# The 32nd largest score found in two half-lists on VectorE instead of one full list

## The edit

Each tile's 516 scores are split into two halves, and VectorE makes `greater` (the larger of each pair) and `lesser` (the smaller), 258 wide each. The full 32 are found in `greater` by four MAX8 and three MATCH_REPLACE8 over 258; the 16 largest of `lesser` by two MAX8 and one MATCH_REPLACE8. A minimum of the two sorted lists, one of them reversed, and a maximum over its 17 elements give the 32nd largest of all. The pair for a tile is made in the middle of the search of the tile two places before it in the same lane (step 5 of 13), so `s_ready` is waited for there.

```diff
@@ -40,6 +40,9 @@
 FILL = -(2.0 ** 64)
 STEEP = 2.0 ** 62
 REMOVED = -3.0e38
+ABOVE_ALL = 3.0e38
+HALF = SK // 2
+LESSER = TOPK // 2
 PAIRS = B // 2
@@ -894,8 +897,14 @@
         qT, kT = sb2("qT", [P, S]), sb2("kT", [P, S])
         vals = sb2("vals", [P, T + 1, HV])
         scores = sb2("scores", [P, T, SK])
-        left = sb2("left", [P, SK])
-        largest = sb("largest", [P, T, TOPK])
+
+        greater, lesser = sb("greater", [P, T, HALF]), sb("lesser", [P, T, HALF])
+        left, left_lesser = sb2("left", [P, HALF]), sb2("left_lesser", [P, HALF])
+
+        largest = sb("largest", [P, T, TOPK + 1])
+
+        largest_lesser = sb("largest_lesser", [P, T, LESSER + 1])
+        joined = sb2("joined", [P, LESSER + 1])
         shift = sb("shift", [P, T, 2])
         factors = sb("factors", [P, 2])
         masked = sb2("masked", [P, SK])
@@ -916,6 +925,7 @@
         s_ps, s_copied, v_ps, v_copied = sem("s_ps"), sem("s_copied"), sem("v_ps"), sem("v_copied")
         values_ps, memory_copied = sem("values_ps"), sem("memory_copied")
         s_ready, found, shifts, dropped = sem("s_ready"), sem("found"), sem("shifts"), sem("dropped")
+        paired = sem("paired")
         subtracted, exps, expT_ps, expT_copied = sem("subtracted"), sem("exps"), sem("expT_ps"), sem("expT_copied")
         pv_done, o_copied = sem("pv_done"), sem("o_copied")
         chain = sem("chain")
@@ -1141,7 +1151,7 @@
             def head(n, u, last=False):
                 for j in range(T):
                     pool.wait_ge(found, n * T + j + 1)
-                    nc.gpsimd.tensor_tensor(shift[:, j, :], largest[:, j, 0:TOPK:TOPK - 1], factors[:, :], ALU.mult) \
+                    nc.gpsimd.tensor_tensor(shift[:, j, :], largest[:, j, 0:TOPK + 1:TOPK], factors[:, :], ALU.mult) \
                         .then_inc(shifts, 1)
                     pool.wait_ge(dropped, n * T + j + 1)
                     nc.gpsimd.tensor_tensor(masked[j % 2][:, :], scores[u][:, j, :], masked[j % 2][:, :], ALU.subtract) \
@@ -1165,46 +1175,75 @@
         @block.vector
         def _(dve):
             count, done = [0], [0, 0]
-            PASSES = 2 * (TOPK // 8) - 1
-
-            def step(n, u, j, k):
-
-
+            STEPS, BEHIND = 13, 6
+
+            def pair(n, u, j):
+
+                if j == 0:
+                    dve.wait_ge(memory_copied, n + 1)
+                    dve.sem_inc(gate["dve"], 1)
+                dve.wait_ge(s_ready, n * T + j + 1)
+                nc.vector.tensor_tensor(greater[:, j, :], scores[u][:, j, 0:HALF], scores[u][:, j, HALF:SK], ALU.max)
+                nc.vector.tensor_tensor(lesser[:, j, :], scores[u][:, j, 0:HALF], scores[u][:, j, HALF:SK], ALU.min) \
+                    .then_inc(paired, 1)
+
+            def link(lane, ins):
+
+                ins.then_inc(chain, 1)
+                count[0] += 1
+                done[lane] = count[0]
+
+            def step(n, u, j, k, last=False):
+
+
+                lane = j % 2
+                if k == 5:
+                    if j + 2 < T:
+                        pair(n, u, j + 2)
+                    elif not last:
+                        pair(n + 1, 1 - u, j + 2 - T)
+                    return
                 if k == 0:
-                    if j == 0:
-                        dve.wait_ge(memory_copied, n + 1)
-                        dve.sem_inc(gate["dve"], 1)
-                    dve.wait_ge(s_ready, n * T + j + 1)
+                    dve.wait_ge(paired, n * T + j + 1)
                     dve.sem_inc(gate["dve"], 1)
-                elif done[j % 2]:
-                    dve.wait_ge(chain, done[j % 2])
-                eight = largest[:, j, k // 2 * 8:k // 2 * 8 + 8]
-                source = left[j % 2][:, :] if k >= 2 else scores[u][:, j, :]
-                if k % 2:
-                    done_pass = nc.vector.match_replace(left[j % 2][:, :], eight, source, REMOVED)
+                elif k != 8 and done[lane]:
+                    dve.wait_ge(chain, done[lane])
+                if k < 8:
+                    k -= k > 5
+                    eight = largest[:, j, k // 2 * 8:k // 2 * 8 + 8]
+                    source = left[lane][:, :] if k >= 2 else greater[:, j, :]
+                    if k % 2:
+                        link(lane, nc.vector.match_replace(left[lane][:, :], eight, source, REMOVED))
+                    else:
+                        link(lane, nc.vector.max(eight, source))
+                elif k == 8:
+                    link(lane, nc.vector.max(largest_lesser[:, j, 1:9], lesser[:, j, :]))
+                elif k == 9:
+                    link(lane, nc.vector.match_replace(left_lesser[lane][:, :], largest_lesser[:, j, 1:9], lesser[:, j, :],
+                                                       REMOVED))
+                elif k == 10:
+                    link(lane, nc.vector.max(largest_lesser[:, j, 9:17], left_lesser[lane][:, :]))
+                elif k == 11:
+                    link(lane, nc.vector.tensor_tensor(joined[lane][:, :], largest[:, j, TOPK - LESSER - 1:TOPK],
+                                                       largest_lesser[:, j, LESSER::-1], ALU.min))
                 else:
-                    done_pass = nc.vector.max(eight, source)
-                if k == PASSES - 1:
-                    done_pass.then_inc(found, 1)
-                else:
-                    done_pass.then_inc(chain, 1)
-                    count[0] += 1
-                    done[j % 2] = count[0]
-
-            def head(n, u, first=False):
-
-
-                for k in range(T // 2 * PASSES):
-                    step(n, u, k // PASSES * 2, k % PASSES)
-                    behind = k - PASSES // 2
+                    nc.vector.tensor_reduce(largest[:, j, TOPK:TOPK + 1], joined[lane][:, :], AX.X, ALU.max) \
+                        .then_inc(found, 1)
+
+            def head(n, u, before=None, last=False):
+
+
+                for k in range(T // 2 * STEPS):
+                    step(n, u, k // STEPS * 2, k % STEPS, last)
+                    behind = k - BEHIND
                     if behind >= 0:
-                        step(n, u, behind // PASSES * 2 + 1, behind % PASSES)
-                    elif not first:
-                        step(None, 1 - u, T - 1, behind + PASSES)
+                        step(n, u, behind // STEPS * 2 + 1, behind % STEPS, last)
+                    elif before is not None:
+                        step(before, 1 - u, T - 1, behind + STEPS)
             def restart():
-                dve.wait_ge(chain, done[1])
+                dve.wait_ge(chain, count[0])
                 dve.sem_clear(chain)
                 count[0], done[0], done[1] = 0, 0, 0
@@ -1220,17 +1259,22 @@
                 last = nc.vector.memset(vals[u][0:M, T, HD:HV], 1.0)
             last.then_inc(made, 1)
             dve.wait_ge(made, 1)
-            head(0, 0, first=True)
+            nc.vector.memset(largest_lesser[:, :, 0:1], ABOVE_ALL).then_inc(chain, 1)
+            dve.wait_ge(chain, 1)
+            dve.sem_clear(chain)
+            pair(0, 0, 0)
+            pair(0, 0, 1)
+            head(0, 0)
             restart()
             with dve.Fori(0, in_loop // 4) as i:
                 for n in range(1, 5):
-                    head(i * 4 + n, n % 2)
+                    head(i * 4 + n, n % 2, i * 4 + (n - 1))
                 restart()
-            head(NH - 3, 1)
-            head(NH - 2, 0)
-            head(NH - 1, 1)
-            for k in range(PASSES - PASSES // 2, PASSES):
-                step(None, 1, T - 1, k)
+            head(NH - 3, 1, NH - 4)
+            head(NH - 2, 0, NH - 3)
+            head(NH - 1, 1, NH - 2, last=True)
+            for k in range(STEPS - BEHIND, STEPS):
+                step(NH - 1, 1, T - 1, k)
 def routed_ffn(nc, a, t, out):
```

## What the kernel has to compute

```python
scores = einsum("bhnd,bhsd->bhns", q, k) * hd ** -0.5 * scale    # s = 512 keys + 4 memory keys
scores = where(diag, neg, scores)
vk = top_k(scores, 32)[0][..., -1:]                              # 32nd largest of 516, for each query
attn = softmax(where(scores < vk, neg, scores))
out = einsum("bhns,bhsd->bhnd", attn, v)
```

## The kernel as it stood

| | |
|---|---|
| median of 3 runs | 2873.62 us (2873.55 to 2875.01) |
| the profiled execution's own span | 2873.3 us |
| VectorE busy | 2593.5 us (90%) |
| TensorE matmul busy | 2207.6 us (77%) |
| ScalarE busy | 1799.5 us (63%) |
| GpSimd busy | 1085.3 us (38%) |
| granted TensorE clock, mean | 0.956 |

### Its profile

The page is one execution under the profiler, slowest core; times in us unless marked ns, Lnnn a source line. Parts: engine busy times, 40 slices in busy tenths (PEclk is TensorE's granted clock), DMA queues, the critical chain, the costliest instruction groups (busy, mean ns, idle before and its releaser), DMA issues. The chain is left out here.

```text
span 2873.3 us, 45810 instructions
## 1 busy us (share of the span) xinstructions
PE 2207.6 (77%) x11578; PEld 1276.1 (44%) x11578; DVE 2593.5 (90%) x6472; ACT 1799.5 (63%) x3324; POOL 1085.3 (38%) x1824
## 2 busy tenths in 40 slices
PE   6884757777787877777777777787777777777687
PEld 3331324444444444444444444444444444444444
DVE  5764979999999999999999999999999999999564
ACT  3442346666666666666666666666666666666455
POOL 4541423333333333333333333333333333333243
PEclk9996879999999999999999999999999999999799
DMA  1000000000000000000000000000000000000122
GB/s 28 11 7 15 15 10 9 9 9 9 9 9 9 9 9 9 9 9 9 9 9 9 9 9 9 9 9 9 9 9 9 9 9 9 9 9 9 30 63 55
DMA packets 58184, 36.47 MB, mean 13 GB/s; under 512 B 37960, under 2 KB 48588, under 8 KB 58157
## 3 DMA queue, kind: packets, MB, share of 16 engines
q1 hardware_dynamic: 55235, 33.53, 5.0%
q0 software_dynamic: 2048, 2.10, 0.4%
q10 hardware_dynamic: 874, 0.55, 0.1%
HBM read 13.87 MB, written 2.10 MB: 6 GB/s over the span
## 5 line engine op out<-in xcount | busy, mean ns | idle before, releaser
L1147 POOL TENSOR_TENSOR c_masked<-c_scores,c_masked 128x516 f32<-128x516 f32 x512 | 655.3, 1280 | 1394.6 <-ACT c_masked L1077 1394.6
L1186 DVE MAX8 c_largest<-c_left 128x8 f32<-128x516 f32 x1536 | 1005.9, 682 | 0.1
L986 PEld LDWEIGHTS c_ps_o<-c_expT,c_vals 128*33 128x33 f32 x5120 | 543.3, 115 | 370.4 <-ACT c_expT L1087 251.5
L974 PE MATMUL c_ps_t<-ident,c_masked 128*128 128x128 f32 x2048 | 345.8, 293 | 465.1 <-ACT c_masked L1082 463.4
L986 PE MATMUL c_ps_o<-c_expT,c_vals 128*33 128x128 f32 x5120 | 693.4, 285 | 6.2 <-ACT c_expT L1087 4.8
L1184 DVE MATCH_REPLACE8 c_left<-c_largest,c_left 128x516 f32<-128x516 f32 x1024 | 695.9, 680 | 0.0
L1082 ACT ACTIVATE c_masked<-c_masked,c_shift 128x516 f32<-128x516 f32 x512 | 369.9, 722 | 349.4 <-POOL c_masked L1147 347.4
L967 PE MATMUL c_ps_s<-c_kT,c_qT 128*128 128x512 f32 x1024 | 558.7, 628 | 35.0 <-ACT c_kT L1049 34.8
L1087 ACT ACTIVATE c_expT<-c_ps_t 128x640 f32<-128x640 f32 x512 | 360.6, 704 | 254.4 <-PE c_ps_t L976 245.1
L974 PEld LDWEIGHTS c_ps_t<-ident,c_masked 128*128 128x128 f32 x2048 | 221.8, 144 | 577.5 <-ACT c_masked L1082 566.8
L1186 DVE MAX8 c_largest<-c_scores 128x8 f32<-128x516 f32 x512 | 353.0, 690 | 49.9 <-DVE c_left L1184 27.1
(11 more groups left out here) (179 smaller groups left out, 1985.1 us busy)
## 6 DMA issues: line engine op xcount, KB each, us to landing
c_x_in<-normedT SPq DMA_DIRECT2D x128, 128.0 KB
d_w_routed<-in_w_routed SPq DMA_DIRECT2D x64, 129.0 KB, 2.0
c_w_qk<-w_qk SPq DMA_DIRECT2D x128, 16.2 KB
c_vals<-mem_v SPq DMA_DIRECT2D x128, 0.5 KB
out<-d_result SPq DMA_DIRECT2D x8, 256.0 KB, 2.6
c_w_vm<-w_vm SPq DMA_DIRECT2D x64, 18.3 KB
e_w<-in_w_b SPq DMA_DIRECT2D x32, 32.5 KB, 1.8
e_w<-in_L_ffn_W SPq DMA_DIRECT2D x32, 32.0 KB, 2.1
```

The lines of the kernel that those rows point to most:

```text
L974: nc.tensor.transpose(ps_t[j % 2][:, c * P:(c + 1) * P], masked[j % 2][:, c * P:(c + 1) * P], t["ident"][:, :])
L986: last = nc.tensor.matmul(ps_o[0:HV, j * P:(j + 1) * P], vals[u][:, c, :], expT[j % 2][:, c, :], start=(c == 0), stop=(c == T))
L1147: nc.gpsimd.tensor_tensor(masked[j % 2][:, :], scores[u][:, j, :], masked[j % 2][:, :], ALU.subtract) \
L1186: done_pass = nc.vector.max(eight, source)
```

## Measured

Run time stayed within half a per cent, up by 0.2%.

The changed kernel takes 2880.07 us (16 runs, 2876.83 to 2886.59) against 2874.43 us before: a ratio of 1.002 (95% interval 1.0013 to 1.0027), or 5.6 us. The profiled execution after spans 2881.7 us.

The account below looks back on a forecast made before the run. Two nearly full rings were taken to bound the loop, VectorE's search (4.4 us a tile) and ScalarE-GpSimd-TensorE's (4.29). The search at 4.5 us adds some 20 us over 512 tiles to 2874.43: 2893 us, 2855 to 2950 in 8 of 10 cases.

Parts of the forecast that it names:

- hardly gets shorter: VectorE's search per tile: seven full passes become twelve half passes or pair operations and two small ones, 4.5 us against 4.4.
- The estimate for a half pass: One VectorE pass over half the width: 0.335 us, with 0.065 us of it fixed, or 0.40 with the value load.
- 0 to 0.1 us a tile more, some 20 us over 512 tiles: VectorE's changed search in the loop was to lengthen every tile by this much, and so the whole kernel; slower had 0.65.
- the other ring: ScalarE's drop over GpSimd, exponential, transposes and copy to the next drop: 4.29 us a tile, more with a head's extra copies.
- the 40 us that the prediction allowed a faster search: If half passes had less fixed cost, the other ring would set the pace and 40 us of waits vanish: 2840 us.
- GpSimd beside the pair: Risk that GpSimd slows VectorE's pair operations; little expected, since the pair comes in GpSimd's pause after its diagonal fill.
- The diagonal needed sooner: Risk that GpSimd's diagonal must be ready some 5 us sooner after `found`, so the rings absorb less of each other's unevenness.

## Review

### Why the prediction was right about the search and wrong about the loop

**Main cause of the outcome.** The loop's pace is set by the ring from ScalarE's drop over GpSimd's subtraction, the exponential, TensorE's transposes and the copy to the next drop: 4.48 us a tile before and after (143.42 us for 32 tiles, 215.07 for 48). VectorE's search lies beside it, so a change to the search hardly moves the time. With the search cut from seven passes to five, 645 us less work, the kernel took 2871.43 us against 2875.24; with GpSimd's subtraction cut from 1.28 to 0.19 us and the search untouched it took 2850.64. And the changed search costs VectorE the same: when it alone set the pace, it took 71.18 us for four heads against 71.14.

**The search "hardly gets shorter": right.** The forecast was 4.5 us a tile against 4.4; the trace has 4.41 against 4.38. The estimate for a half pass, 0.335 us with 0.065 fixed, was met. The Trainium skill (Perfetto Trace Analysis, Optimizing Scalar/DVE Operations) gives about 60 ns of overhead to a VectorE operation on SBUF; the 0.60 and 0.335 us of passes of 516 and 258 elements agree (0.335 less the 0.265 that 258 elements more cost leaves 0.07). Halving the width while going from 7 passes to 12 such operations and two small ones gives back in fixed cost all that it saves in streaming. Rounding up made the forecast 0.1 us too long for a tile, which is all of the difference that it then priced.

**"0 to 0.1 us a tile more, some 20 us over 512 tiles": the step that failed.** VectorE's difference was put on the path in every tile, although the prediction had named the other ring as nearly full too. It summed that ring only for its shortest tile, 4.29 us, and gave no price to the "more" of the others; over a head it is 17.61 us, and with TensorE's low-clock stretches 4.48 us a tile. VectorE, at 71.14 of 71.7 us, had 0.57 us of room in four heads, and the 0.04 us that the change added went into it. The loop's pace stayed where it was, though little of the room is left: at one tile of every 16 the changed kernel's drop does wait for the threshold, by 0.04 to 0.07 us. The size was wrong as well: 0.04 us in four heads is 1.3 us over the stage, not 20, even where VectorE sets the pace. Its pause at the loop's end, 0.93 us before and 0.73 after, gives back most of what the longer tiles take. For the same reason the 40 us that the prediction allowed a faster search, down to 2840 us, were wrong too: a search shorter by 1.26 us a tile gave 3.8 us. Waits of 49.9 us on VectorE and 39.4 on GpSimd are no reserve when ScalarE's drop, the next step of the ring, does not wait.

**What did make it 5.6 us slower.** Mostly the start. In the profiled executions the stage that holds the loop is 7.1 us longer (2306.3 us against 2299.2). The first tile's search has no earlier work to hide behind and needs the pairs of two tiles and 12 steps: from the first fill to the first shift 10.3 us against 7.3, so 3.0 us. Taking the lesser half out brought it to 7.0 us, and the kernel to 2875.58 us, level with before. About 2 us more stand in the next tiles, where TensorE runs at half clock (granted clock 0.50 from 414 to 420 us): 11.3 us from drop to drop for the two tiles that took 9.05 at the same place before. The kernel without the lesser half has such a stretch there too, so why it comes early stays open, and so do the remaining 2 us. The prediction gave the start no price. That the time was longer, as forecast, and inside the range is therefore luck: the steady loop, where it had put the loss, did not lose it.

**GpSimd beside the pair: rightly put low.** The prediction named two risks, and contention with GpSimd was the first. In the last stage, 256-wide products beside GpSimd's took 4.71 us for eight, where two undisturbed ones take 0.75. The pair's operations took 423 and 421 ns on average, as other 256-wide products of the same execution do (424 and 425 ns): in mid loop one such pair starts at 1403.78 us, after GpSimd's diagonal fill (1403.22 to 1403.51), and ends at 1404.54, before its next instruction at 1404.70. The Trainium skill (SBUF — State Buffer, Who interferes with whom) has the rule that a VectorE instruction with two SBUF inputs contends with a GpSimd one that reads SBUF; the last stage agrees with it. That the pair escapes it by its place in time is only read from the timeline; no run moved the pair to test it.

**The diagonal needed sooner: almost no price.** This was the second risk. VectorE waited 16.6 us for it in 512 tiles, 10.8 of them at the first. GpSimd's waits for the threshold rose from 39.4 to 631.8 us, nearly all of it inside the time that the ring needs anyway: ScalarE's drop waited 6.7 us, 5.3 of them at the first tile.

### What to carry to other kernels

An engine that is 90% busy, and shows hardly a gap in the loop, need not set the pace: find the ring that closes on itself, sum it over a whole period with its odd tiles, and compare it with the full engine's sum over the same period. The Trainium skill (Perfetto Trace Analysis, Identifying the Most-Contended Engine) says to optimize first the engine with the highest occupancy; by busy share that was VectorE, and here the measurement decides otherwise: 645 us less work on it gave 3.8 us, and 1.1 us a tile off the ring gave 24.6, of which 18.7 lie inside the loop's stage. When a change halves the width of passes, count its operations: at 0.07 us fixed of 0.335, twelve half passes cost what seven full ones did.

### What the runs showed that was not expected

TensorE's granted clock falls to half (0.5 of full, 1.2 of 2.4 GHz) for about 3 us at a time in the middle of a steady loop, twice in 143 us before and three times in 215 us after. The records place these stretches at a head's last or first tile; one in the kernel before, from 1234.4 us on, begins as TensorE ends the next heads' projections. What brings them on is not shown. Each adds 1.0 to 1.6 us to the ring, about 2.4 us in eight heads, 1.7% of the loop's time. They come with the search cut short as well.

VectorE's loop end, every four heads, costs a pause of 0.93 us before and 0.73 after, where nothing else holds it. Beside 71.14 us that is more than the change to the search.
